# Graph network on one core: lookups summed on TensorE, attention coefficients and column numbers in PSUM, four rows per weighing operation

### Which function is being tuned?

```python
# relational layer
msg = hw.reshape(N_REL * num_nodes, -1)[edge_type * num_nodes + src] * norm[:, None]   # norm = 1 / degree[relation, dst]
out = segment_sum(msg, dst) + x @ self_weight + bias
# attention layer, 8 heads x 64
e = leaky_relu(al_src[src] + al_dst[dst], 0.2)
ex = exp(e - segment_max(e, dst)[dst])
alpha = ex / (segment_sum(ex, dst)[dst] + 1e-16)
out = segment_sum(h[src] * alpha[:, :, None], dst) + b
```

### Which lines change?

- The three bf16 parts of a lookup are three matmuls of one third of the columns that accumulate in one place, where one matmul gave three products and VectorE added them. So a batch has 12 lookup matmuls, each with the same one-hot weights as the other two of its visit, and the reduce on VectorE is gone.
- VectorE reads the looked-up values from PSUM.
- In the attention passes the coefficients are written twice, to PSUM (bank 6) for the weighing and to the rows, where the sum of the coefficients needs them. The column numbers of the one-hot are copied to PSUM (bank 7) at the start of each attention pass and read there.
- One operation weighs four visits, where one weighed two.

```diff
-AT_ONCE = 2
+AT_ONCE = 4
...
+        coef_ps = banks[:, 6, 0:BATCH * HEADS].rearrange("p (b h) -> p b h", b=BATCH)
+        iota_ps = banks[:, 7, 0:P]
...
-                    values, n_values = parts_of(what), 3 * lookup_values(what)[1]
+                    values, n_values = parts_of(what), lookup_values(what)[1]
...
                         for k in range(BATCH):
-                            last = pe.matmul(banks[:, 4 + s, k * n_values:(k + 1) * n_values], onehot_t[:, s, k * P:(k + 1) * P],
-                                             values[:, bass.ds(found[k], 1), 0:n_values], start=True, stop=True)
+                            for c in range(3):
+                                last = pe.matmul(banks[:, 4 + s, k * n_values:(k + 1) * n_values], onehot_t[:, s, k * P:(k + 1) * P],
+                                                 values[:, bass.ds(found[k], 1), c * n_values:(c + 1) * n_values], start=(c == 0), stop=(c == 2))
...
+                    if what == "att8":
+                        step(dve.tensor_copy(iota_ps, iota_col[:, :]))
...
-                    def join_look_up(b, s, n_values):
-
-                        dve.wait_ge(sem("looked_up"), at["looked_up"] + b + 1)
-                        dve.tensor_reduce(looked_up[:, :, 0:n_values],
-                                          banks[:, 4 + s, 0:BATCH * 3 * n_values].rearrange("p (b c v) -> p b v c", b=BATCH, c=3), AX, ALU.add
-                                          ).then_inc(sem("joined"), 1)
-                        dve.wait_ge(sem("joined"), at["joined"] + b + 1)
+                    def values_of(s, n_values):
+
+                        return banks[:, 4 + s, 0:BATCH * n_values].rearrange("p (b v) -> p b v", b=BATCH)
...
-                        dve.tensor_tensor(factor[:, :, 0:R], rel_hot[:, :, :], looked_up[:, :, 0:R], ALU.mult).then_inc(sem("factor_made"), 1)
+                        dve.tensor_tensor(factor[:, :, 0:R], rel_hot[:, :, :], values_of(s, R), ALU.mult).then_inc(sem("factor_made"), 1)
...
-                        dve.tensor_tensor(onehot[:, s, :, :], iota_col[:, :].unsqueeze(1).to_broadcast([P, BATCH, P]),
+                        dve.tensor_tensor(onehot[:, s, :, :], iota_ps.unsqueeze(1).to_broadcast([P, BATCH, P]),
                                           of_batch(visit_dst, b).unsqueeze(2).to_broadcast([P, BATCH, P]), ALU.is_equal)
-                        join_look_up(b, s, 2 * HEADS)
+                        dve.wait_ge(sem("looked_up"), at["looked_up"] + b + 1)
...
-                        dve.tensor_tensor(factor[:, :, :], rows_g[:, r * BATCH:(r + 1) * BATCH, HC:ROW], looked_up[:, :, :], ALU.mult).then_inc(sem("factor_made"), 1)
+                        dve.tensor_tensor(factor[:, :, :], rows_g[:, r * BATCH:(r + 1) * BATCH, HC:ROW], values_of(s, 2 * HEADS), ALU.mult
+                                          ).then_inc(sem("factor_made"), 1)
                         dve.wait_ge(sem("factor_made"), at["factor_made"] + b + 1)
+                        dve.tensor_tensor(coef_ps, factor[:, :, 0:HEADS], factor[:, :, HEADS:2 * HEADS], ALU.max).then_inc(sem("coef_made"), 1)
                         dve.tensor_tensor(rows_w[:, s, :, HC:HC + HEADS], factor[:, :, 0:HEADS], factor[:, :, HEADS:2 * HEADS], ALU.max
                                           ).then_inc(sem("coef_made"), 1)
-                        dve.wait_ge(sem("coef_made"), at["coef_made"] + b + 1)
+                        dve.wait_ge(sem("coef_made"), at["coef_made"] + 2 * b + 2)
                         for k in range(0, BATCH, AT_ONCE):
                             dve.tensor_tensor(rows_w[:, s, k:k + AT_ONCE, 0:HC].rearrange("p b (h c) -> p b h c", h=HEADS),
                                               rows_g[:, r * BATCH + k:r * BATCH + k + AT_ONCE, 0:HC].rearrange("p b (h c) -> p b h c", h=HEADS),
-                                              rows_w[:, s, k:k + AT_ONCE, HC:HC + HEADS].unsqueeze(3).to_broadcast([P, AT_ONCE, HEADS, HID]), ALU.mult
+                                              coef_ps[:, k:k + AT_ONCE, :].unsqueeze(3).to_broadcast([P, AT_ONCE, HEADS, HID]), ALU.mult
                                               ).then_inc(sem("weighted"), AT_ONCE)
```

More of the change, by code:

```diff
@@ L99, in gained @@
     if kind == "pass":
-        out = {"sum_ready": V, "weighted": V, "sums_free": WINDOWS + 2, "onehot_turned": NB, "looked_up": NB, "joined": NB,
-               "factor_made": 2 * NB if what == "norm" else NB, "coef_made": NB, "window_out": WINDOWS if what == "norm" else 2 * WINDOWS}
+        out = {"sum_ready": V, "weighted": V, "sums_free": WINDOWS + 2, "onehot_turned": NB, "looked_up": NB, "factor_made": NB,
+               "relation_made": NB if what == "norm" else 0, "coef_made": NB if what == "norm" else 2 * NB, "window_out": WINDOWS if what == "norm" else 2 * WINDOWS}
         out.update({f"gathered{s}": len(range(s, V, ROW_SLOTS)) * 16 for s in range(ROW_SLOTS)})
@@ L204, in gnn_kernel @@
         look_parts = sb("parts", [P, W * 3 * 2 * HEADS], BF16)
-        looked_up = sb("looked_up_values", [P, BATCH, 2 * HEADS])
         factor = sb("factor", [P, BATCH, 2 * HEADS])
@@ L945, in _ @@
             for phase, (kind, what) in enumerate(PHASES):
-                at = {x: before(phase, x) for x in ("weighted", "sums_free", "onehot_turned", "joined", "tile_staged", "tile_copied", "product_copied")}
+                at = {x: before(phase, x) for x in ("weighted", "sums_free", "onehot_turned", "factor_made", "tile_staged", "tile_copied", "product_copied")}
                 at.update({f"gathered{k}": before(phase, f"gathered{k}") for k in range(ROW_SLOTS)})
@@ L1062, in look_up @@
                         if later(b, 2):
-                            pe.wait_ge(sem("joined"), at["joined"] + b - 1)
+                            pe.wait_ge(sem("factor_made"), at["factor_made"] + b - 1)
                         pe.wait_ge(sem("onehot_turned"), at["onehot_turned"] + b + 1)
                         for k in range(BATCH):
-                            last = pe.matmul(banks[:, 4 + s, k * n_values:(k + 1) * n_values], onehot_t[:, s, k * P:(k + 1) * P],
-                                             values[:, bass.ds(found[k], 1), 0:n_values], start=True, stop=True)
+                            for c in range(3):
+                                last = pe.matmul(banks[:, 4 + s, k * n_values:(k + 1) * n_values], onehot_t[:, s, k * P:(k + 1) * P],
+                                                 values[:, bass.ds(found[k], 1), c * n_values:(c + 1) * n_values], start=(c == 0), stop=(c == 2))
                         last.then_inc(sem("looked_up"), 1)
@@ L1429, in _ @@
             for phase, (kind, what) in enumerate(PHASES):
-                at = {x: before(phase, x) for x in ("sum_ready", "looked_up", "joined", "factor_made", "coef_made", "sums_free",
+                at = {x: before(phase, x) for x in ("sum_ready", "looked_up", "relation_made", "factor_made", "coef_made", "sums_free",
                                                     "tile_transposed", "tile_staged", "product_copied")}
@@ L1634, in turn_onehot @@
                         dve.tensor_scalar(onehot_t[:, s, :], targets_f[:, r, :], iota_part[:, 0:1], None, ALU.is_equal).then_inc(sem("onehot_turned"), 1)
-                    def join_look_up(b, s, n_values):
-                        dve.wait_ge(sem("looked_up"), at["looked_up"] + b + 1)
-                        dve.tensor_reduce(looked_up[:, :, 0:n_values],
-                                          banks[:, 4 + s, 0:BATCH * 3 * n_values].rearrange("p (b c v) -> p b v c", b=BATCH, c=3), AX, ALU.add
-                                          ).then_inc(sem("joined"), 1)
-                        dve.wait_ge(sem("joined"), at["joined"] + b + 1)
+                    def values_of(s, n_values):
+                        return banks[:, 4 + s, 0:BATCH * n_values].rearrange("p (b v) -> p b v", b=BATCH)
                     def weigh_onehots(b, s, r, turn):
                         dve.tensor_tensor(rel_hot[:, :, :], iota_rel[:, :, :], of_batch(visit_type, b).unsqueeze(2).to_broadcast([P, BATCH, R]),
-                                          ALU.is_equal).then_inc(sem("factor_made"), 1)
-                        join_look_up(b, s, R)
-                        dve.wait_ge(sem("factor_made"), at["factor_made"] + 2 * b + 1)
-                        dve.tensor_tensor(factor[:, :, 0:R], rel_hot[:, :, :], looked_up[:, :, 0:R], ALU.mult).then_inc(sem("factor_made"), 1)
-                        dve.wait_ge(sem("factor_made"), at["factor_made"] + 2 * b + 2)
+                                          ALU.is_equal).then_inc(sem("relation_made"), 1)
+                        dve.wait_ge(sem("looked_up"), at["looked_up"] + b + 1)
+                        dve.wait_ge(sem("relation_made"), at["relation_made"] + b + 1)
+                        dve.tensor_tensor(factor[:, :, 0:R], rel_hot[:, :, :], values_of(s, R), ALU.mult).then_inc(sem("factor_made"), 1)
```

(1 more changed line is left out.)

### Where does the old version spend its time?

The page is one execution under the profiler, slowest core; times in us unless marked ns, Lnnn a source line. Parts: engine busy times, 40 slices in busy tenths (PEclk is TensorE's granted clock), DMA queues, the critical chain, the costliest instruction groups (busy, mean ns, idle before and its releaser), DMA issues.

```text
span 5542.2 us, 99930 instructions
## 1 busy us (share of the span) xinstructions
PE 3978.5 (72%) x18840; PEld 2931.8 (53%) x18841; DVE 3506.7 (63%) x8759; ACT 936.8 (17%) x2494; POOL 2666.5 (48%) x2488
## 2 busy tenths in 40 slices
PE   6555557995555555495888888875788888884787
PEld 3321115864444444384666666654566666663787
DVE  8969994214444444434777777764577777777698
ACT  8702452020000000023000000002000000001553
POOL 0000000006777777401777777760577777772343
PEclk9979999995555555597999999997899999997899
DMA  2001236752333333262777777760577777772233
GB/s 58 2 2 52 90 117 259 275 203 70 78 77 77 76 76 76 80 261 89 222 220 223 219 221 222 221 192 32 173 221 222 220 220 220 221 221 80 104 129 102
DMA packets 329494, 820.44 MB, mean 148 GB/s; under 512 B 66784, under 2 KB 186544, under 8 KB 316593
## 3 DMA queue, kind: packets, MB, share of 16 engines
q0 software_dynamic: 155136, 489.97, 31.2%
q1 hardware_dynamic: 174257, 329.20, 17.7%
HBM read 748.34 MB, written 70.61 MB: 148 GB/s over the span
## 4 chain that ended last, share of the span: by engine, by line
PE 29%; POOL 25%; issue 20%; DVE 14%; DMA 5%; ACT 5%; DVEq 1%; ACTq 0%; SPq 0%; POOLq 0%
POOL arena L638 25%; PE banks L1084 9%; PE banks L961 7%; DMA arena<-att_table,visit_src 3%; PE banks L1066 3%; PE banks L1125 3%; PE banks L939 3%; DVE arena L1160 2%; DVE arena L1381 2%; DVE arena L1592 1%; DVE x_cur L1426 1%; DVE arena L1595 1%; DVE arena L1676 1%; ACT arena L685 1%; ACT arena L690 1%
## 5 line engine op out<-in xcount | busy, mean ns | idle before, releaser
L1084 PE MATMUL banks<-arena 128*128 128x260 f32 (+1 forms) x8080 | 1997.9, 407 | 326.0 <-issue 193.7
L638 POOL DMA_INDIRECT arena<-att_table,visit_src x1616 | 1726.9, 1069 | 522.6 <-issue 476.7
L1084 PEld LDWEIGHTS banks<-arena 128*128 128x128 f32 x8080 | 1598.5, 220 | 562.6 <-issue 383.5
L638 POOL DMA_INDIRECT arena<-rel_table,visit_rel_row x808 | 768.6, 951 | 1524.2 <-DVEq L1622 1259.4
L1676 DVE TENSOR_TENSOR arena<-arena 128x1024 f32<-128x1024 f32 x808 | 953.8, 1222 | 41.9
L1066 PE MATMUL banks<-parts,arena 128*128 x2424 | 460.0, 195 | 555.0 <-issue 322.5
L1066 PEld LDWEIGHTS banks<-parts,arena 128*128 128x128 bf16 x2424 | 235.1, 98 | 927.2 <-issue 923.1
L794 ACT ACTIVATE arena<-banks 128x260 f32 (+3 forms) x125 | 40.2, 363 | 3200.4 <-PE banks L1084 3200.4
L1639 DVE TENSOR_REDUCE looked_up_values<-banks 128x64 f32<-128x192 f32 (+1 forms) x606 | 191.2, 315 | 529.2 <-PE banks L1066 529.2
L1670 DVE TENSOR_TENSOR factor<-arena,looked_up_values 128x64 f32<-128x64 f32 x404 | 94.1, 233 | 567.2 <-DMA arena<-att_table,visit_src 567.1
L939 PE MATMUL banks<-arena 128*128 128x400 f16 x1184 | 278.6, 344 | 202.5 <-DVE arena L1381 114.0
(11 more groups left out here) (281 smaller groups left out, 3930.4 us busy)
## 6 DMA issues: line engine op xcount, KB each, us to landing
arena<-c_matrix SPq DMA_DIRECT2D x36, 3200.0 KB, 10.7
arena<-visit_rows SPq DMA_DIRECT2D x606, 128.0 KB
arena<-c_matrix SPq DMA_DIRECT2D x28, 1600.0 KB, 7.0
c_matrix<-arena SPq DMA_DIRECT2D x200, 200.0 KB, 1.9
arena<-att_table,visit_src POOLq DMA_INDIRECT x1616
rel_table<-arena SPq DMA_DIRECT2D x26, 512.0 KB, 2.6
att_table<-arena SPq DMA_DIRECT2D x52, 256.0 KB, 2.0
arena<-rel_table,visit_rel_row POOLq DMA_INDIRECT x808
```

The source lines that it names most:

```text
L638: pool.indirect_dma_start(rows_g[:, n % ROW_SLOTS, 0:cols], None, table, bass.IndirectOffsetOnAxis(ap=index[:, n:n + 1], axis=0)).then_inc ...
L1084: last = pe.matmul(flat_banks[:, bass.ds(bank_of[k] + 512 * x, cols)], onehot[:, s, k, :], row, start=False, stop=True, skip_group_check=True)
```

### How long did it take before?

| | |
|---|---|
| time, median of 3 | 5549.34 us (5541.04 to 5557.86) |
| profiled execution: time, span | 5544.04 us, 5542.2 us |
| busy share of the span: PE, DVE, ACT, POOL | 72%, 63%, 17%, 48% |
| chain that ended last, by engine | PE 29%, POOL 25%, issue 20%, DVE 14%, DMA 5%, ACT 5% |
| 2650 to 3390 us (first attention pass): PE, DVE, POOL busy | 616.09, 535.44, 575.49 of 740 us |
| the same stretch: granted TensorE clock, DMA share | 0.98, 0.76 |
| 1650 to 2600 us: granted TensorE clock | 0.61 |

### Faster or slower?

Run time went up by 10.8%.

The changed kernel took 6151.74 us (median of 4, 6145.53 to 6155.2) against 5551.06 us before (median of 4): a ratio of 1.1082, 95% interval 1.1063 to 1.1102, slower by 601 us.

A forecast was written before the change was run, and what follows sets the result against it. The prediction took TensorE to pace the passes after the change: 566 us more in the attention passes and 141 us in the norm pass, on 5549, gave 6256, so about 6250 us, range 5400 to 6600.

The forecast's parts named there:

- That TensorE would set the pace: Attention passes: with 12 lookups for 4 a batch, TensorE paces the passes and GpSimd's 0.43 us only makes GpSimd wait.
- An added lookup at 0.22 us: TensorE, per batch: with addresses partly shared, each added lookup costs 0.33 - 0.11 = 0.22 us, eight cost 1.76 us.
- addresses not shared at all (0.33 us each): TensorE's added lookups: without shared addresses each costs 0.33 us, and the kernel would be near 6600 us.
- 0.36 us of idle time that would hide some of it: TensorE, ahead of a batch's first lookup: idle 0.36 us may hide some of 1.76 us, leaving 1.40 us.
- Half as much in the norm pass: Norm pass, 202 of 606 batches: half the attention passes' added cost for each, 0.70 us, 141 us in all.
- That GpSimd's freed time would not show: GpSimd, attention passes: 0.43 us a batch, 174 us over 404 batches, is freed but only makes GpSimd wait.
- The strongest way to a faster end: Added lookups issue under 0.1 us each, hidden in TensorE's idle time; GpSimd's 174 us come through: 5375 us; faster, chance 0.20.

### Why was the prediction right, and which terms were mis-sized?

The prediction forecast 6250 us, slower, in a range of 5400 to 6600; the changed kernel took 6152 us.

**The main cause.** TensorE's instruction stream paces the passes, and the change put eight matmuls a batch into it, each with a register operation for its own address. Each added matmul cost 0.135 us of issue (a visit's lookup went from 0.33 to 0.60 us), so eight cost 1.08 us a batch, in 606 batches 654 us; some of it was hidden, and 601 us were measured. The new lookups alone, in the kernel before, made it slower by the same ratio, 1.109 against 1.108; with the old lookups put back alone, the changed kernel took 5519.8 us and the loss was gone. With the added matmuls kept and only their register operations gone (all three reading the first third), it took 5519 us: it is the operation, not the matmul, its weights or its columns. Nor is it the reading of another third: with three different thirds at fixed addresses, and no register operation in any lookup, the kernel took 5324 us.

**That TensorE would set the pace: right.** It was read from a lookup spacing of 0.33 us of which 0.23 was idle on "issue", and from a batch that left little room. TensorE's share of the chain of work that ended last went from 29% to 66%, and GpSimd's from 25% to none.

**An added lookup at 0.22 us: too dear.** The estimate took three address operations of 36 ns off a lookup of 0.33 us and left the rest, so eight were to cost 1.76 us a batch. The three were indeed shared, and one operation of another kind (a median of 52 ns) came for each matmul; the price was 0.135 us, 1.08 for eight. The remainder of the old lookup was thus not a price of the matmul: the weight loads of three matmuls without a register operation between them fitted in 0.14 us. For addresses not shared at all (0.33 us each) the prediction named a time near 6600 us; by its own steps that sum is 5549 + 2.28 x 404 + 1.14 x 202, about 6700.

**0.36 us of idle time that would hide some of it: hardly there.** The sum made it 1.40 us a batch in the attention passes, 566 us; 0.93 us and 373 us were measured. By the true price of 1.08 us about 0.15 us was hidden, not 0.36 (by the median lookup of the attention passes, 0.58 us against 0.33, it was 0.1). That gap before the first lookup was not room: after the change it stands there still, 0.37 us. What did shrink is TensorE's wait ahead of the sums: 0.48 us for the weighing in the earlier trace rows, 0.40 us of issue after.

**Half as much in the norm pass: wrong.** The step counted 0.70 us a batch, 141 us; the pass lost 1.04 us a batch, 209 us, nearly all of the 1.08. The halving had no row behind it. The rows of a norm batch's first lookup, before and after, show that TensorE's idle time ahead of it does not shrink when lookups are added:

```profile
1901.82 0.10 PEld L1066 LDWEIGHTS banks<-parts,arena 128*128 128x128 bf16 x1 [1.35 <-issue]
```

```profile
2004.51 0.40 PEld L1069 LDWEIGHTS banks<-parts,arena 128*128 128x128 bf16 x3 [1.34 <-issue]
```

It is the stream's own work, not a reserve: before and after, TensorE's sequencer runs ten register operations of the lookup's line in this gap. The two wrong sizes, 193 us too much in the attention passes and 68 us too little here, offset each other in part, so some of the nearness of 6250 to 6152 us is luck.

**That GpSimd's freed time would not show: right.** The prediction had 0.43 us a batch, 174 us, freed by the PSUM operand and lost to TensorE's pace. Gathers did fall from a mean of 1069 to 946 ns, 199 us in all, and the changed kernel's GpSimd spent it waiting for slots. Even without the new lookups the gain was 14 us (ratio 0.9975, interval 0.9963 to 0.9988), since TensorE had next to no room before the change: from sum to sum a batch of the second attention pass took a median of 5.41 us before and 5.35 us in that run.

**The strongest way to a faster end was priced wrong.** It said that lookups issuing back to back would let the 174 us through, at 5375 us. With no register operation ahead of the added matmuls their weight loads did start some 20 ns apart (three of 0.098 us each within 0.14), and the time was 5519 us, because the four old lookups of a batch still took 0.33 us each. Only with no register operation in any lookup did the gathers set the pace again, at 1.25 us a visit, and the kernel take 5324 us.

**Clock.** In the attention passes the granted clock fell from 0.98 to 0.91, a mean of stretches at 2.4 and at 1.2 GHz, and about a third of the sums took 5.2 to 5.5 us in place of 3.77. That is not where the loss comes from, as TensorE's rows of the changed kernel show:

```profile
4655.15 5.46 PE L1087 MATMUL banks<-arena 128*128 128x260 f32 x16 [0.43 <-issue]
4660.44 0.66 PE L1069 MATMUL banks<-parts,arena 128*128 x12
4661.51 3.77 PE L1087 MATMUL banks<-arena 128*128 128x260 f32 x16 [0.40 <-issue]
...
4667.90 3.77 PE L1087 MATMUL banks<-arena 128*128 128x260 f32 x16 [0.43 <-issue]
```

From the long sum to the next one 6.36 us pass, from the short one 6.39. Over the second attention pass the median is 6.39 us after both kinds (65 long sums, 136 short). While a long sum runs, the sequencer goes on with the register operations of the next lookups, so that these then take 0.66 us: it is the sequencer that sets the pace, not the array. The norm pass, at 0.50 (1.2 GHz) before and after, lost more by the batch, and the clock was back at 0.98 with the lookups put back and with the three matmuls at one address.

### What carries over to other kernels?

Idle time that a profile calls "issue" need not be free; here it was the sequencer's register operations. Count those between two instructions, as well as the instructions, before adding work to that engine. A loop over three parts at register-held addresses paid here for one more register operation, some 0.13 us, with each added part; one wider matmul with a reduce elsewhere avoided it (5519.8 us, with the rest of the change kept). When two engines are both nearly full, freeing one of them is worth only what the other leaves, here 14 of 199 us.

### What did the runs show of the hardware?

A register operation (median 52 ns) ahead of a short matmul lengthened the stream by 0.13 to 0.14 us. The runs don't settle what makes up the difference. Sums that took 5.46 us in place of 3.77 did not lengthen a batch that the sequencer paced (6.36 against 6.39 us).

Short matmuls by themselves issue fast: with fixed addresses, twelve matmuls of 16 columns, each with its own weight load of 128x128 bf16, took 0.45 us from the first start to the last end. One of them takes 0.17 us, so they start some 25 ns apart ((0.45 - 0.17) / 11). The Trainium skill, "TensorE: Matmul & The Clock Gate", section "Wait — 56ns, not 53.3ns?", puts the least distance of two matmul starts at about 25 ns. The trace agrees, with 25 ns.

A gather's preparation on GpSimd beside a VectorE weighing with two SBUF inputs took 1.38 to 1.55 us in the rows; beside one with an input in PSUM, which also weighed four visits in place of two, it took about 0.95 us. The Trainium skill, "SBUF — State Buffer", section "Who interferes with whom", says that a VectorE instruction with two SBUF inputs contends with a GpSimd instruction that reads SBUF, and that one with at most one such input, outside VectorE's two-port modes, does not. The trace agrees: a mean of 946 ns with the PSUM operands, 1069 and 1122 ns in the two kernels without them. No run tells the PSUM operand from the four visits at once.
